# The fill of the ones beside the values: one GpSimd instruction, or eight of two tiles each

### What is the reference?

```python
xn = _layernorm(x)                                   # x: 4 x 2048 x 256
q, k, v = split_heads(xn @ Wq + bq), ...             # 16 heads of 16 columns
energy = q @ k.T + bias_table[clip(rel)]             # 2048 x 2048 for each head and batch
att = softmax(energy / (sqrt(256) * temp)) @ v
x = x + (att @ Wp + bp) + ffn(xn)                    # ffn: 256 -> 1024 -> 256, gelu, binarised weights
```

### What does the change do?

The fill of the ones beside the values becomes a loop of eight instructions, of two tiles each, with a wait of GpSimd for its own last instruction after each; the semaphore counts to 8, and TensorE's wait before the first product with the values asks for 8. The list of steps is the same.

```diff
--- before.py
+++ after.py
@@ -681,7 +681,7 @@
                 tiles = range(TILES * h + 4 * quad, TILES * h + 4 * quad + 4)
                 pe.wait_ge(ring_taken, EXP_DONE[tiles[-1]])
                 if h == quad == 0:
-                    pe.wait_ge(v_ones_ok, 1)
+                    pe.wait_ge(v_ones_ok, QT // 2)
@@ -1280,8 +1280,9 @@
             def ones_beside_v():
-                pool.memset(v_ones[:, :, :, HDIM:VCOLS], 1.0).then_inc(v_ones_ok, 1)
-                pool.wait_ge(v_ones_ok, 1)
+                for t in range(0, QT, 2):
+                    pool.memset(v_ones[:, t:t + 2, :, HDIM:VCOLS], 1.0).then_inc(v_ones_ok, 1)
+                    pool.wait_ge(v_ones_ok, t // 2 + 1)
```

### What does the profiler show before the change?

The page is one execution under the profiler, slowest core; times in us unless marked ns, Lnnn a source line. Parts: engine busy times, 40 slices in busy tenths (PEclk is TensorE's granted clock), DMA queues, the critical chain, the costliest instruction groups (busy, mean ns, idle before and its releaser), DMA issues.

```text
span 417.5 us, 8797 instructions; the slowest of 8 cores (414.3 to 417.5 us)
## 1 busy us (share of the span) xinstructions
PE 401.8 (96%) x3159; PEld 150.2 (36%) x3159; DVE 374.6 (90%) x783; ACT 353.7 (85%) x390; POOL 197.7 (47%) x271
## 2 busy tenths in 40 slices
PE   6699999999999999999999999999999999999996
PEld 6565633323332323222343332222223232532363
DVE  5976989999999999999999999999999999898634
ACT  1678648899999999999977989999999989789870
POOL 8733613242957465634220269665355362274220
PEclk9799989999999999999999999999999999999999
DMA  7633153523032312132322040224222221300002
GB/s 195 196 73 100 37 116 66 111 40 80 0 79 57 86 27 70 40 102 42 80 44 75 4 115 3 55 64 81 40 54 80 40 79 22 99 2 16 2 2 100
DMA packets 22517, 26.91 MB, mean 64 GB/s; under 512 B 5270, under 2 KB 15194, under 8 KB 22474
## 3 DMA queue, kind: packets, MB, share of 16 engines
q1 hardware_dynamic: 22474, 26.35, 26.2%
HBM read 18.72 MB, written 1.20 MB: 48 GB/s over the span
## 4 chain that ended last, share of the span: by engine, by line
PE 82%; DVE 7%; ACT 5%; issue 3%; POOL 2%; DMA 1%; ACTq 0%; POOLq 0%; DVEq 0%
PE ps L689 27%; PE ps L642 19%; PE ps L663 13%; PE ps L591 4%; ACT exps L887 3%; PE ps L619 3%; DVE peaks L1098 2%; PE ps L673 2%; PE ps L758 2%; PE ps L778 2%; PE ps L759 2%; PE ps L701 1%; PE ps L742 1%; PE ps L556 1%; PE ps L743 1%
## 5 line engine op out<-in xcount | busy, mean ns | idle before, releaser
L1098 DVE TENSOR_REDUCE peaks<-ps 128x1 f32<-128x512 f32 x448 | 283.1, 684 | 13.6 <-PE ps L642 10.5
L887 ACT ACTIVATE exps<-ps,exp_scale 128x1024 f32<-128x1024 f32 x256 | 268.4, 1115 | 11.9 <-PE ps L663 9.6
L689 PE MATMUL ps<-exps,v_ones 128*32 128x512 f32 x1024 | 135.9, 604 | 0.1
L642 PE MATMUL ps<-k_stack,q_stack 48*128 48x512 f16 x512 | 135.2, 384 | 0.7 <-DVE peaks L1098 0.2
L663 PE MATMUL ps<-q_stack,k_stack 50*128 50x512 f16 x512 | 109.5, 382 | 1.7 <-ACT exps L887 1.2
L642 PEld LDWEIGHTS ps<-k_stack,q_stack 48*128 48x128 f16 x512 | 36.5, 93 | 110.3 <-DVE peaks L1098 82.4
L1352 POOL TENSOR_SCALAR peak_rest<-peak 128x4 f32<-128x4 f32 x32 | 7.1, 221 | 119.8 <-DVE peak L1103 89.0
L1095 DVE CUSTOM_DVE_ANT_0 ps<-ps,bias_max 128x512 f32<-128x512 f32 x64 | 42.8, 714 | 0.8 <-PE ps L642 0.5
L663 PEld LDWEIGHTS ps<-q_stack,k_stack 50*128 50x128 f16 x512 | 25.6, 93 | 45.7 <-ACT exps L887 33.4
L689 PEld LDWEIGHTS ps<-exps,v_ones 128*32 128x32 f32 x1024 | 20.5, 108 | 40.5 <-issue 38.0
L1239 POOL TENSOR_TENSOR early<-early,zero_col 128x512 f16<-128x512 f32 x16 | 16.6, 1040 | 21.6 <-DVE x_in L1123 12.4
(11 more groups left out here) (170 smaller groups left out, 449.3 us busy)
## 6 DMA issues: line engine op xcount, KB each, us to landing
bias_max<-bias_dram SPq DMA_DIRECT2D x16, 640.0 KB, 4.6
bias_exp<-bias_dram SPq DMA_DIRECT2D x32, 80.0 KB, 3.0
x_in<-in_x SPq DMA_DIRECT2D x4, 512.0 KB, 7.5
q_stack<-q_part SPq DMA_DIRECT2D x30, 64.0 KB, 2.4
k_stack<-k_part SPq DMA_DIRECT2D x30, 64.0 KB, 2.3
k_stack<-k_part SPq DMA_DIRECT2D x34, 32.0 KB, 2.0
q_stack<-q_part SPq DMA_DIRECT2D x34, 32.0 KB, 2.0
hid_parts<-in_w1t SPq DMA_DIRECT2D x1, 1024.0 KB, 11.2
```

Source lines behind the costliest of these rows:

```text
L642: pe.matmul(ps[:, max_slot(place), :], q_stack[rows, n % SLOTS, queries], k_stack[rows, n % SLOTS, pair * CHUNK:(pair + 1) * CHUNK], start ...
L689: last = pe.matmul(ps[g * VCOLS:(g + 1) * VCOLS, ATT_BANK, :], v_ones[:, key_tile, n, :], exps[:, tile % RING, :], start=quad == 0, stop=q ...
L887: act.activation(exps[:, at:at + len(tiles), :], ps[:, bank:bank + len(tiles), :], ACT.Exp, scale=exp_scale[:, 0:1]).then_inc(ring_taken, 1)
L1098: dve.tensor_reduce(into, src, AX.X, ALU.max).then_inc(unit_done, 1)
```

### How fast was the old version?

| | |
|---|---|
| median of 3 runs | 419.54 us (419.19 to 476.56) |
| the profiled execution | 419.29 us |
| its span, slowest core (core 1) | 417.5 us |
| spans of the eight cores | 414.3 to 417.5 us |
| busy share of core 1's span | PE 96%, DVE 90%, ACT 85%, POOL 47% |
| granted TensorE clock, mean of each core | 0.988 to 1.000 |

### Faster or slower?

New time over old: 0.9953, so close to no change.

The changed kernel takes 417.51 us (median of 6 runs, 416.95 to 418.32) against 419.44 for the kernel before. The ratio is 0.9953, with a 95% interval of 0.9943 to 0.9963: 0.5% faster, clear of noise and far inside two per cent. The profiled execution took 416.95 us, its slowest core 415.2. The forecast was 417.1, with a range of 415.5 to 419.4: the direction and the mechanism came out, and the gain was 1.93 us instead of 2.42. A median is over all runs of a kernel, also the few in which a part of the chip ran slower; the ratios leave those out. The mean span of the eight cores fell by 1.9 us, from 415.9 to 414.0. Which cores got their head start, and where the others left it, is the more useful part of this case.

What follows compares the result with a forecast made beforehand. TensorE bounds most of the span; the change moves only the start, held by L1030 behind GpSimd's fill. Slowest core 417.5 - 2.42 = 415.1, with 1.79 is 416.9, with 0.25 for the median 417.1 us; range 415.5 to 419.4.

Steps and rivals of the forecast that it cites:

- What is removed: VectorE's L1030, held until GpSimd's fill of ones ends, would end at 9.66 instead of 12.08 on core 1: 2.42 us earlier.
- The port passes in a gap of 0.06 us: Between two fill pieces, GpSimd's 0.06 us wait lets VectorE's L1030 in; most of the forecast's chance rested on it.
- the overlap at 12.07 to 12.08: Trace evidence for the port passing: L1030 runs until 12.08, GpSimd's next memset is recorded from 12.07.
- GpSimd keeps the port: Rival: GpSimd holds the port from piece to piece, L1030 ends at 13.14 or later, 420.6 to 421.2 us; chance 0.11.
- What is added: Eight pieces keep GpSimd busy until 13.07, `w_last` 1.13 us later; `factors` starts at about 13.85; costs nothing.
- The slack of L858, 4.2 us: On ScalarE, `q_factor` done at 15.45 and L858 beginning at 19.65 leave 4.2 us, so GpSimd's lateness costs nothing.
- The sum, "417.5 - 2.42 = 415.1": Core 1's end moves forward by L1030's full 2.42 us; at 415.1 it stays the slowest core.
- The head start carries: Time won before the first exponentials lasts to the end: the rest takes 359.9 us on core 1, 360.0 on core 0.
- Given back at the port: Rival: L1038, casts and L993 meet GpSimd's tables, 0.3 to 1.05 us each; 418.1 to 419.1 us; chance 0.19.
- The forecast that L1038 would be held from 17.96 to 18.93: On cores like 4, VectorE's L1038 waits for GpSimd's tables until 18.93 instead of 18.63: 0.3 us given back.

Runs made afterwards that it cites:

- e2: The change's eight pieces, but GpSimd waits for the semaphore only once, behind the last, instead of after each: 419.92 us, ratio 1.0012 to the kernel before.
- e8: The change with the fill made twice, 16 pieces, so that GpSimd's later work starts later: 419.89 us, ratio 1.0002 to the kernel before.
- e4: The changed kernel itself, run again as the mark for the other runs: 417.35 us, ratio 0.9942 to the kernel before.
- e6: The change with 9 more filler matmuls on TensorE ahead of the first chunk's projection L591: 417.42 us, ratio 0.9947 to the kernel before.
- e5: The change with TensorE's filler matmuls ahead of L577 cut from 13 to 6: 418.78 us, ratio 0.9977 to the kernel before.
- e1: The fill in two pieces of eight tiles, where the change has eight of two: 418.52 us, ratio 0.9975 to the kernel before.

### Why was the prediction right, and what it had wrong?

- **What is removed.** Right, and shown by three experiments: L1030 stands still for GpSimd (two steps with two pieces, none with the other form, the last piece without waits). The end was worked out to within 0.03 us on cores with early weights in the change.
- **The port passes in a gap of 0.06 us.** Right for the change. The reason given, the overlap at 12.07 to 12.08, was thin; e2 shows that the gap is needed, and without it the rival "GpSimd keeps the port" happens, with L1030 at 12.36.
- **What is added.** The pieces, the end of the fill and the start of `factors` were right to 0.04 us. That they cost nothing was right for the change.
- **The slack of L858, 4.2 us,** failed in size. It was taken from core 1, whose TensorE ran at the low clock level (0.50). On core 0 of the change `q_factor` is done at 15.73 and L858 begins at 17.71: 2.0 us. In e8 the fill's doubling ate it, and the time was 2.5 us longer.
- **The sum, "417.5 - 2.42 = 415.1",** is the step that was too generous, and that it came near the measured time is in part luck. The slowest core of the profiled execution did end at 415.2, but it was core 7, with late weights and a first exponential only 0.65 us earlier than before (55.22 against 55.87); it was last because its clock was 0.98 from 56 to 146 us, where the other seven had 1.00. Core 1, for which the sum was made, had late weights this time and ended at 414.0. Three things took part of the head start. First, the weights' DMA: four of eight cores of the change had L1030 behind 10.1. Second, the fillers: L577 was taken to follow L1030 at once, and it did on the cores where they ran fast, but they held it back on one core of this profile and on six of e4's. The trace before could have told: core 0's TensorE had stood still for only 1.09 us, since its fillers ran to 11.04. Third, the clock: cores 0 and 4 had 1.00 from 15 to 22 us before and 0.6 to 0.9 after. On core 0 L591 is 2.42 us earlier, L853 behind it 0.75 and the first exponentials 1.58. What came back in between lies beside L993, which is no longer held (0.16 us for 1.05). That the clock alone took the rest of 0.8 is argued from these rows, since e6, which kept the clock up, lost the gain again at the port.
- **The head start carries.** From the first exponentials to the end, core 0 takes 359.0 us after the change and 360.0 before. Over all cores of both profiles the rest is 358.4 to 359.0 us where the clock reads 1.00 from 56 to 146 us, and 359.9 to 360.0 where it reads 0.98. The two cores compared in the prediction both had 0.98, so the comparison was sound but hid a source of 1.5 us that no run ties to the preparation and that helps to pick the slowest core. The first exponentials themselves are no sharp mark: before the change, cores 0 and 4 ran alike until 46 us and then had them at 55.89 and 57.08.
- **Given back at the port.** L1038 and L993, named as the candidates, mostly got shorter. The forecast that L1038 would be held from 17.96 to 18.93 by a `tensor_scalar` of GpSimd's tables was wrong: on core 0 it asked at 17.97, inside that instruction, and took 0.29 us.

```profile
17.97 0.29 DVE L1038 TENSOR_SCALAR exps<-ident,ends 128x128 f32<-128x128 f32 x1
```

```profile
16.66 2.09 POOL L1291 TENSOR_SCALAR exps<-exps,bias_scale 16x512 f32<-16x512 f32 x1
```

So the prediction's premise that VectorE stands still until GpSimd's instruction is over holds for the fill, the casts and `tensor_tensor`, and fails for this one. The cast L1007, of up to 1.35 us on two cores of the change's first profile and of 2.50 on one core of e4, was the real meeting; the prediction named the casts only in passing.

Why the clock falls where it does after the change isn't settled. With the standstill before L591 filled it stayed up from 15 to 22 us on every core but one (0.83 there); that the standstill alone decides isn't shown, since before the change a standstill of the same 2.2 us left the clock at 1.00 on four cores.

### What carries over to other kernels?

An instruction that lasts many times as long as its twins, with an end in common over the cores and starts that differ, is likely to wait inside its own span for another engine: look for what ends 0.1 us before. If that is a long fill on GpSimd, either cut it into pieces with a wait behind each, or write VectorE's instruction in a form that the fill doesn't hold. Before a head start is booked in full, ask of each engine that benefits what it was doing until then (fillers, a load that was hidden), and take slack from the core that has the least of it.

### What did the runs show of the hardware?

- A VectorE `tensor_scalar`, or a cast, on float32 in SBUF that began during GpSimd's fill or a `tensor_tensor` waited not for that instruction's end but for the next gap in GpSimd's row. A wait of GpSimd for its own semaphore (0.06 us) was such a gap. An instruction of VectorE that began 0.1 us before it or earlier got in (core 6 of e5 and core 7 of e4), one that began 0.01 to 0.04 us before it did not (e1 and the change). Without a gap the hold was up to 3.09 us over seven memsets (e2, core 2), and 2.50 over two `tensor_tensor` (e4, core 7).
- A GpSimd `tensor_scalar` on 16 partitions did not hold VectorE over its whole length. L1038 took its 0.29 us in the middle of L1291 (core 0 of the change). Where it began together with L1297 it was over 0.69 us behind that one's start, while L1297 went on for 0.82 us (core 7: 20.16, and 20.98).
- A memset on GpSimd of 512 elements in each partition costs 0.52 us alone and 0.47 in a row without waits.
- A granted clock of 1.00 in the profile did not always go with TensorE's full pace. On core 3 of e5 it reads 1.00 from 12 to 15 us, while the matmuls of that stretch start 0.43 us apart instead of 0.22 to 0.27:

```profile
12.00:15.00 3.00, 2.91 (x16) 2.72 (x15) 2.36 (x11) 1.87 (x5) 2.57 (x7) 1.00 1.07 293
```
